# The product of two merged attention weights: fp16 halves in three passes in place of fp32

### What is the reference?

```python
q = _lin_lora(x, _dequant(codes_attn[0], scales_attn[0]), lora_A_h[0], lora_B_attn[0])
k = _lin_lora(x, _dequant(codes_attn[1], scales_attn[1]), lora_A_h[1], lora_B_attn[1])
v = _lin_lora(x, _dequant(codes_attn[2], scales_attn[2]), lora_A_h[2], lora_B_attn[2])
attn = (q + k + v) / 3.0
o = _lin_lora(attn, _dequant(codes_attn[3], scales_attn[3]), lora_A_h[3], lora_B_attn[3])
x1 = x + o
g = _lin_lora(x1, _dequant(codes_gu[0], scales_gu[0]), lora_A_h[4], lora_B_gu[0])
u = _lin_lora(x1, _dequant(codes_gu[1], scales_gu[1]), lora_A_h[5], lora_B_gu[1])
h = jax.nn.silu(g) * u
d = _lin_lora(h, _dequant(codes_down, scales_down), lora_A_down, lora_B_down)
return x1 + d
```

### What was edited?

`wa` and `w3` are kept as fp16 halves, `wa16` and `w316`, in the same memory. The merged sums stay in `wa` (for n's first three pieces, until the last addition) and in `suma`. For the third and the fourth piece of each block, ScalarE makes the high half (HIGH) and VectorE the low one (LOW), eight of each in all. They join the dealt list; SLOT_STEPS stays as it is. The product of C then takes 12 fp16 products for a block instead of four fp32 ones, and waits for the last LOW instead of the last merge. Both factors are scaled by 64, and the scale is taken out when C is read.

```diff
+        def has_halves(q):
+            return q >= ATTN or q % 4 >= 2
+
         VEC_FIRST, SCA_FIRST = [], []
         PIECES = ATTN + 3 * FIRST_UNITS
         for q in range(PIECES + 1):
-            after = [(q - 1, n) for n in ((SCALE, LORA, LOW) if q > ATTN else (SCALE, LORA))] if q else []
+            after = [(q - 1, n) for n in ((SCALE, LORA, LOW) if has_halves(q - 1) else (SCALE, LORA))] if q else []
...
-            SCA_FIRST += [(q, e) for e in range(NTERM)] + ([(q - 1, HIGH)] if q > ATTN else [])
+            SCA_FIRST += [(q, e) for e in range(NTERM)] + ([(q - 1, HIGH)] if q and has_halves(q - 1) else [])
...
             def attn_term(p, e):
+                if e == HIGH:
+                    act.wait_ge(amerged, p + 1)
+                    nc.scalar.activation((wa16 if p % 4 == 2 else w316)[:, p // 4, 0, :], suma[:, p % 3, :], ACT.Copy, scale=WS).then_inc(ahi, 1)
+                    return
...
+                if step == LOW:
+                    done = 2 * n + k - 1
+                    vec.wait_ge(ahi, done)
+                    halves = wa16 if k == 2 else w316
+                    vector.scalar_tensor_tensor(halves[:, n, 1, :], mine, WS, halves[:, n, 0, :], ALU.mult, ALU.subtract).then_inc(alow, 1)
+                    return
+                target = wa[:, n, :] if k < 3 else mine
...
-                        vector.tensor_tensor(target, mine, target, ALU.add).then_inc(amerged, 1)
+                        vector.tensor_tensor(target if k == 1 else mine, mine, target, ALU.add).then_inc(amerged, 1)
...
-            pe.wait_ge(amerged, ATTN)
+            pe.wait_ge(alow, 2 * KT)
             for i in range(KT):
                 if i >= 2:
                     pe.wait_ge(out1_read, 8 * B + i - 5)
                 for k in range(KT):
-                    mm(ps[:, C_BANKS[i], :], wa[:, k, i * P:(i + 1) * P], w3[:, k, :], start=(k == 0), stop=False)
+                    three(ps[:, C_BANKS[i], :], lambda h: wa16[:, k, h, i * P:(i + 1) * P], lambda h: w316[:, k, h, :], k == 0, False)
                 mm(ps[:, C_BANKS[i], i * P:(i + 1) * P], ident[:, :], ident3[:, :], start=False, stop=True).then_inc(c_ps, 1)
```

More of the change, by code:

```diff
@@ L138, in build @@
         wa = reg_e[:, 0:KT * D].rearrange("p (k n) -> p k n", k=KT)
-        w3 = reg_e[:, KT * D:2 * KT * D].rearrange("p (k n) -> p k n", k=KT)
+        wa16 = reg_e[:, 0:KT * D].bitcast(F16).rearrange("p (k h n) -> p k h n", k=KT, h=2)
+        w316 = reg_e[:, KT * D:2 * KT * D].bitcast(F16).rearrange("p (k h n) -> p k h n", k=KT, h=2)
         fin_g = reg_e[:, 0:SPC * D].rearrange("p (s d) -> p s d", s=SPC)
@@ L280, in build @@
         amerged = sem("amerged")
+        ahi = sem("ahi")
+        alow = sem("alow")
         aba_ps = sem("aba_ps")
@@ L715, in _ @@
                 act.wait_ge(c_ps, k + 1)
-                nc.scalar.activation(cpair[:, 0, k, :], ps[:, C_BANKS[k], :], ACT.Copy, scale=WS / 3.0).then_inc(c_hi, 1)
+                nc.scalar.activation(cpair[:, 0, k, :], ps[:, C_BANKS[k], :], ACT.Copy, scale=1.0 / (3.0 * WS)).then_inc(c_hi, 1)
             first_steps(MOE_TILES + KT)
@@ L938, in attn_step @@
                 blocks = "p (b c) -> p b c"
-                target = (wa if k < 3 else w3)[:, n, :]
                 mine = suma[:, p % 3, :]
+                if step == LOW:
[5 more added lines that the diff above has]
+                target = wa[:, n, :] if k < 3 else mine
                 if step == SCALE:
@@ L1069, in _ @@
                     if n == 0 and t == 1:
-                        vector.tensor_scalar(ident3[:, :], ident[:, :], 3.0, None, ALU.mult).then_inc(ident_ready, 1)
+                        vector.tensor_scalar(ident3[:, :], ident[:, :], 3.0 * WS * WS, None, ALU.mult).then_inc(ident_ready, 1)
                     if t == (4 if n == 0 else 2):
@@ L1124, in _ @@
                 vec.wait_ge(c_hi, k + 1)
-                vector.scalar_tensor_tensor(cpair[:, 1, k, :], ps[:, C_BANKS[k], :], WS / 3.0, cpair[:, 0, k, :], ALU.mult,
+                vector.scalar_tensor_tensor(cpair[:, 1, k, :], ps[:, C_BANKS[k], :], 1.0 / (3.0 * WS), cpair[:, 0, k, :], ALU.mult,
                                             ALU.subtract).then_inc(c_ready, 1)
```

### What does the profiler show before the change?

The page is one execution under the profiler, slowest core; times in us unless marked ns, Lnnn a source line. Parts: engine busy times, 40 slices in busy tenths (PEclk is TensorE's granted clock), DMA queues, the critical chain, the costliest instruction groups (busy, mean ns, idle before and its releaser), DMA issues.

```text
span 724.5 us, 10881 instructions
## 1 busy us (share of the span) xinstructions
PE 703.3 (97%) x3506; PEld 326.7 (45%) x3506; DVE 539.4 (74%) x943; ACT 398.2 (55%) x655; POOL 12.9 (2%) x27
## 2 busy tenths in 40 slices
PE   3899999999999999999999999999999999999996
PEld 3444454444444445545544444444444444444443
DVE  6687797888998966677767667685777668997644
ACT  5669785889757656657656354454535442421111
POOL 0014000000000000000000000000000000000000
PEclk9999999999999999999999999999999999999999
DMA  8923135311252220221220111111110325301111
GB/s 298 344 98 59 38 121 205 102 44 44 73 190 72 75 71 27 62 59 57 58 85 33 58 46 41 58 34 57 56 59 29 122 109 205 144 1 58 58 50 65
DMA packets 31605, 62.81 MB, mean 87 GB/s; under 512 B 4896, under 2 KB 5120, under 8 KB 31136
## 3 DMA queue, kind: packets, MB, share of 16 engines
q1 hardware_dynamic: 29744, 56.44, 23.7%
q0 software_dynamic: 1824, 5.91, 2.7%
HBM read 53.24 MB, written 9.09 MB: 86 GB/s over the span
## 4 chain that ended last, share of the span: by engine, by line
PE 93%; DVE 3%; issue 1%; DMA 1%; ACT 1%; SPq 0%; ACTq 0%; DVEq 0%
PE ps L1242 29%; PE ps L1243 29%; PE ps L1244 29%; PE ps L1408 2%; PE ps L1297 1%; PE ps L1451 1%; DMA ident<-in_eye 1%; DVE suma L926 1%; PE ps L1300 1%; PE ps L1254 1%; DVE reg_c L1117 1%; PE ps L1327 0%; DVE reg_a L823 0%; SPq L401 0%; ACT reg_d L672 0%
## 5 line engine op out<-in xcount | busy, mean ns | idle before, releaser
L585 ACT ACTIVATE term<-codes,tbias 128x512 f32<-128x512 int32 x290 | 190.5, 715 | 10.2 <-DVE suma L926 7.3
L1242 PE MATMUL ps<-reg_b,reg_c 128*128 (+1 forms) x448 | 169.8, 379 | 0.0
L1243 PE MATMUL ps<-reg_b,reg_c 128*128 (+1 forms) x448 | 169.8, 379 | 0.0
L1244 PE MATMUL ps<-reg_b,reg_c 128*128 (+1 forms) x448 | 169.8, 379 | 0.0
L926 DVE SCALAR_TENSOR_TENSOR suma<-term,suma 128x512 f32<-128x512 f32 x174 | 119.6, 687 | 16.9 <-ACT term L585 13.4
L1143 DVE SCALAR_TENSOR_TENSOR reg_d<-ps,reg_d 128x512 f32<-128x512 f32 x56 | 38.6, 690 | 97.0 <-PE ps L1244 84.9
L733 ACT ACTIVATE reg_d<-reg_d 128x512 f16<-128x512 f32 x56 | 35.4, 632 | 113.8 <-DVE reg_d L1143 113.8
L1242 PE MATMUL ps<-reg_c,reg_d 128*128 128x512 f16 x224 | 85.1, 380 | 0.0
L1244 PE MATMUL ps<-reg_c,reg_d 128*128 128x512 f16 x224 | 84.9, 379 | 0.0
L1243 PE MATMUL ps<-reg_c,reg_d 128*128 128x512 f16 x224 | 84.9, 379 | 0.0
L729 ACT ACTIVATE reg_d<-ps 128x512 f32<-128x512 f32 x56 | 33.3, 594 | 79.9 <-PE ps L1244 79.9
(11 more groups left out here) (185 smaller groups left out, 881.8 us busy)
## 6 DMA issues: line engine op xcount, KB each, us to landing
codes<-in_unit_codes SPq DMA_DIRECT2D x42, 256.0 KB, 2.7
scl<-in_unit_scales SPq DMA_DIRECT2D x84, 128.0 KB, 3.0
reg_b<-in_w SPq DMA_DIRECT2D x7, 1024.0 KB, 5.4
codes<-in_attn_codes SPq DMA_DIRECT2D x16, 256.0 KB, 2.7
m_store<-reg_c POOLq DMA_DIRECT2D x2, 2048.0 KB, 8.5
reg_c<-in_w SPq DMA_DIRECT2D x4, 768.0 KB, 9.1
reg_c<-in_x SPq DMA_DIRECT2D x2, 1024.0 KB, 14.2
reg_b<-in_x SPq DMA_DIRECT2D x3, 512.0 KB, 6.1
```

The lines of the kernel that those rows point to most:

```text
L585: nc.scalar.activation(term[:, e, :], codes_k, ACT.Relu, bias=tbias[:, ws, e:e + 1], scale=NF4_TERMS[e][0] * (WS if ws else 1.0)).then_inc ...
L1242: mm(dst, stationary(0), moving(0), start=first, stop=False)
L1243: mm(dst, stationary(0), moving(1), start=False, stop=False)
L1244: return mm(dst, stationary(1), moving(0), start=False, stop=last)
```

### How fast was the old version?

| what | value |
|---|---|
| time, median of 3 runs | 726.49 us (726.24 to 727.69) |
| time of the profiled execution | 726.19 us |
| its span | 724.5 us |
| TensorE (PE) busy | 703.3 us, 97% |
| VectorE (DVE) busy | 539.4 us, 74% |
| ScalarE (ACT) busy | 398.2 us, 55% |
| granted TensorE clock, all 40 slices | 0.9 or more of full speed |

### What was expected?

TensorE and VectorE were taken to run level at C, VectorE having at most 0.1 us to spare. TensorE's saving is idled away; VectorE's 1.4 us lateness plus a little for ScalarE gives 726.5 + 1.6 = 728.1 us, range 726.2 to 730.6.

### What happened to the run time?

Run time went up by 0.86%.

| what | before | changed |
|---|---|---|
| time, median (runs) | 727.44 us (6) | 732.98 us (6) |
| profiled execution, its own time | 726.19 us | 733.49 us |
| its span | 724.5 us | 731.8 us |

The ratio is 1.0086, with a 95% interval of 1.0073 to 1.0100: the change costs about 6 us. The forecast was 728.1 us with a range up to 730.6 us, so the direction was right, and the size and the range were wrong. In the profiled pair the spans differ by 7.3 us.

A forecast was written before the change was run, and what follows sets the result against it.

The forecast's parts named there:

- TensorE saves 4 us in the product, and VectorE has nothing to spare there, so the saving brings nothing.: Product of C: TensorE saves 4 us; VectorE keeps up with at most 0.1 us to spare and gets eight more operations.
- TensorE idles 4.4 us between the experts and C.: Before C: the last low half ends at 208.9 us, TensorE idles 4.4 us, which eats the whole saving.
- The steps dealt before about 172 us fall into VectorE's idle time.: Experts, before about 172 us: VectorE's added operations there fall into its idle time; no cost was counted for them.
- A little, some 0.2 us, for waits on ScalarE's new operations.: Waits on ScalarE's eight new operations: "a little" on top of 1.4 us, making 1.6 us together.
- The longer time would come from a lower granted clock after the idle time.: After TensorE's idle time: a granted clock below the present 1.00 would give a longer time than forecast; no size given.
- The end moves by 1.4 to 1.6 us from C on.: Last block of C: TensorE gets it at 223.6 instead of 222.2 us; 1.4 us, 1.6 with ScalarE waits, stay to the end.
- The term for VectorE's own lateness: Product of C: VectorE's last halving starts at 222.9 instead of 221.47 us, so TensorE gets the block 1.4 us later.
- The strongest opposite case: At C: all eight operations fall into idle time, time stays 726.4 us; no own chance, within 0.2% got 0.38.

The follow-up runs named there:

- the later steps: Changed kernel with two dealt steps moved past the last token's low half: 732.52 us; the same with dummy products in the two waits ahead of C: 730.49 us.

### Why the prediction had the direction right and the size wrong

The main cause: the change puts eight more steps into the queue of VectorE, which already set the pace in two places, and eight into that of ScalarE. Operations that TensorE waits for stand behind them, and TensorE pays for the lateness twice, once by waiting and once by products at half clock after the wait. With the added halving steps alone, the product left in fp32 and waiting for the merge as before, the kernel took 733.88 us against 726.25 us before; with the three-pass product alone (no halves made) and dummy products in its waits it took 726.35 us against 726.18. With dummy products in the waits of the whole change it took 729.68 us instead of 732.98 (0.5% above the kernel before in place of 0.9%). No run adds VectorE's steps without ScalarE's; which of the two made TensorE wait is read from the traces.

The ledger of the changed kernel in the profiled pair, from TensorE's starts between the low-rank product at 67 us and the tenth product of the stage after C. (The *stretch* below runs from that same product to the low-rank products at about 275 us: 207.96 us before, 215.48 us changed. The part ahead of it varies by itself from run to run, and the part behind it took 449.7 us in both.)

| term | us |
|---|---|
| wait for the last token's low half, 1.63 instead of 0.53 | +1.1 |
| half clock after it, 7.72 instead of 6.03 for the same work | +1.7 |
| wait for a merge ahead of a low-rank product, late by way of ScalarE | +0.7 |
| two waits ahead of C, 2.30 and 2.05 | +4.35 |
| half clock in the first block of C, 4.79 instead of 2.59 | +2.2 |
| shorter product, 4 x (3.54 - 2.59) | -3.8 |
| wait for the last block of C, from start to start (0.98 - 0.22) | +0.8 |
| sum (measured: 162.94 - 155.41 = 7.5; the rest is in no term) | +7.05 |

The points of the prediction:

- *TensorE saves 4 us in the product, and VectorE has nothing to spare there, so the saving brings nothing.* Right. The saving was 3.8 us, and with the three-pass product alone TensorE got the last block of C at 222.31 us (before 222.21). With dummy products in its two waits there the time was that of before.
- *TensorE idles 4.4 us between the experts and C.* Right in the sum: 2.30 us for the last merge, which a low-rank product needs, and 2.05 us for the last low half. VectorE's last addition to the mixture came 1.3 us late against TensorE (1.2 forecast), and the last low half ended 1.94 us after the start of that addition (1.95 forecast). Luck had a part: the forecast counted two new low halves between 172 us and that addition and there were three, with a wait of 0.46 us for ScalarE between them; and it said that five or six of the eight come before the last halving of C, where all eight do, since the product waits for them. And these waits came 3.7 us later than before (the last expert product starts 140.75 us after the low-rank product at 67 us, before 137.07).
- *The steps dealt before about 172 us fall into VectorE's idle time.* This step failed. Idle time later in the experts does not help an operation that somebody waits for earlier. At 112 us the second of the new low halves stood directly ahead of the last token's low half, which came 1.1 us late, and TensorE waited 1.63 us instead of 0.53. Of this lateness 0.7 us were there at 101 us, before any new half, from the other steps that the longer list put into the slots. With the half clock after the wait, and the 0.7 us of the next point, the experts ended 3.7 us late. Moving two steps past that point cut the wait to 0.23 us.
- *A little, some 0.2 us, for waits on ScalarE's new operations.* This term was too small. A high half stood ahead of an expert's activation in ScalarE's queue, waited 0.74 us for its merge and made the activation, the router's softmax and the merge behind it 1.4 us late against TensorE, which waited 0.73 us for that merge. With the two steps moved, the high half waited 1.80 us and TensorE 1.78.
- *The longer time would come from a lower granted clock after the idle time.* It was named and given no price: the sum has nothing for it. It was 1.7 us in the second expert and 2.2 us in C, together 3.9; dummy products in the waits gave back 4.0 us over the traced stretch and 3.3 us in the median (2.8 us by the ratios to the kernel before). At C the slow block is not hidden behind VectorE, since VectorE had to wait 2.38 us for it.
- *The end moves by 1.4 to 1.6 us from C on.* The term for VectorE's own lateness was sized well: 7.5 us less the 3.7 of the experts and the 2.2 of the clock at C leaves 1.6. With dummy products in the waits it stands by itself: the experts ended 2.0 us late and the tenth product of the next stage came 3.6 us late.

So the forecast counted the lateness at C, and left out the two waits in the experts (1.1 and 0.7 us) and both prices of the clock (1.7 and 2.2 us). The strongest opposite case, that all eight operations vanish in idle time and the time stays, was wrong for the same reason: the steps alone cost 7.4 us of stretch.

How the change as a whole comes to no more than the steps alone: it gains on those (+7.4 us) the 3.8 us of shorter products, and loses the wait of 2.05 us for the last low half, the 0.8 us at the last block of C, and a slow first block that loses 2.2 us instead of 1.3 (5.01 less 3.70).

What stays open: the time that moving the two steps gives. By the experts' end it was 2.0 us in the trace, over the traced stretch 2.9 us, in the medians 0.5 us, and the start of the program, which varies by up to 2.2 us, lies between. Also open is what ScalarE's high halves cost without VectorE's low ones, as no run has the one without the other.

### What carries over to other kernels?

Before moving work to an engine with idle time, look not at its busy share but at each operation that another engine waits for, and at what will now stand ahead of it in the queue. A new operation that must itself wait holds up all that stands behind it: here the high half with its wait of 0.74 us on ScalarE, an engine that was busy 55%. A saving on the engine that is busy 97% is worth nothing where the next stage waits for another engine; the last row of that other engine's chain, here the halving of the last block of C, tells this beforehand. When a forecast has TensorE idle in the midst of dense work (1.63 us was enough here, 0.53 us was not), put a price on slow products after it, or fill the wait with dummy products and see whether the time changes.

### What did the runs show of the hardware?

- A wait of 1.63 us in otherwise dense work was followed by some eight products at half clock. They started 0.427 us apart instead of 0.216, which are the two levels, 1.2 and 2.4 GHz. The Trainium skill, TensorE: Matmul & The Clock Gate, Part 1, gives 426.7 and 215.7 ns for back-to-back products of 512 columns at these two; the trace agrees.
- The same wait need not cost the same. After 1.78 us in one run the clock stayed at 1.00, and after 1.77 us at the same place of a nearly equal kernel the next 5.7 us had a granted clock of 0.70. After 0.53 us it stayed in every trace here. Two waits of 1.16 and 2.18 us with three products between cost 1.6 us.
- Dummy products of 256 columns, 0.11 us each, in a part of PSUM that nobody used kept the clock at 1.00 over all three waits of the changed kernel. They did not hold up the awaited work: the router product started 0.06 us after the end of the operation it waited for, with them and without.
- The first 66 us of the program vary by up to 2.2 us: the low-rank product at their end starts at 68.37 and at 66.18 us in the two kernels with the later steps, whose instructions are the same up to there. The clock was at 0.86 from 10 to 22 us in three of the profiled runs (the steps alone, the later steps, and the product alone with dummy products), and 0.98 or 1.00 in the others.
